# One routine of single super-blocks for the two convolutions, the end of propagation and the attention pass

**Trace summary.** One profiled execution on the slowest core, in us unless ns is written; L12 is line 12 of the kernel. 1 busy time (PEld: TensorE's weight loads), 2 busy tenths in 40 slices (PEclk: granted clock), 3 DMA queues, 4 the chain that ended last, 5 costly groups with the idle time before them and its releaser, 6 DMA issues. The chain is left out here.

```text
span 10582.0 us, 157976 instructions
## 1 busy us (share of the span) xinstructions
PE 7116.8 (67%) x25992; PEld 4415.7 (42%) x25992; DVE 6007.6 (57%) x9104; ACT 4035.7 (38%) x8299; POOL 7249.8 (69%) x7212
## 2 busy tenths in 40 slices
PE   6823344666767676767676767653777888777798
PEld 3412222343444454545454545442433434333476
DVE  6723588787445444544454445443775444455698
ACT  3511122455333333333333333320554434355566
POOL 5767787565777677767776777777665767655466
PEclk9955566777777677767776767655888999999765
DMA  6676677787222222222222222233776767677532
GB/s 104 119 96 120 158 218 212 214 236 206 75 72 76 70 77 71 77 70 77 71 76 70 77 70 77 72 97 95 211 216 191 221 202 229 207 228 226 164 118 88
DMA packets 1147387, 1415.83 MB, mean 134 GB/s; under 512 B 533184, under 2 KB 780334, under 8 KB 1147115
## 3 DMA queue, kind: packets, MB, share of 16 engines
q1 hardware_dynamic: 641963, 932.55, 30.4%
q0 software_dynamic: 230208, 229.98, 11.1%
q10 hardware_dynamic: 275056, 251.76, 7.8%
HBM read 886.03 MB, written 560.78 MB: 137 GB/s over the span
## 5 line engine op out<-in xcount | busy, mean ns | idle before, releaser
L916 POOL DMA_INDIRECT G<-tab,idx_src_gl x3600 | 3436.3, 955 | 1325.9 <-issue 1064.0
L949 DVE TENSOR_TENSOR_SCAN ST<-K,ST,psT 64x512 f32<-64x512 bf16 x900 | 1144.1, 1271 | 575.6 <-PE psT L998 519.4
L998 PE MATMUL psT<-ident,M 128*64 128x128 f32 x3600 | 759.7, 367 | 791.7 <-issue 704.9
L1303 POOL DMA_INDIRECT G<-tab,idx_src_gl x800 | 979.3, 1224 | 361.2 <-issue 243.9
L1706 POOL DMA_INDIRECT G<-tab,idx_src_gf x800 | 788.9, 986 | 465.8 <-issue 245.4
L998 PEld LDWEIGHTS psT<-ident,M 128*64 128x64 f32 x3600 | 506.6, 148 | 1022.0 <-issue 933.2
L931 DVE TENSOR_TENSOR M<-G,a_src 128x256 f32<-128x256 f32 x900 | 355.1, 424 | 744.7 <-DMA G<-tab,idx_src_gl 735.7
L1896 DVE TENSOR_TENSOR_SCAN ST<-KW,ST,psG 64x512 f32<-64x512 bf16 (+1 forms) x300 | 384.8, 1283 | 611.1 <-ACT psG L1819 565.4
L1005 PEld LDWEIGHTS psB<-ident,ST 64*128 64x128 f32 x3600 | 499.3, 210 | 430.3 <-issue 430.3
L1005 PE MATMUL psB<-ident,ST 64*128 64x64 f32 x3600 | 635.5, 309 | 58.4 <-issue 58.4
L1303 POOL DMA_INDIRECT G<-tab,idx_src_gf x400 | 468.2, 1170 | 249.2 <-PE psT L1339 128.8
(11 more groups left out here) (287 smaller groups left out, 16837.4 us busy)
## 6 DMA issues: line engine op xcount, KB each, us to landing
tab<-SR ACTq DMA_DIRECT2D x550, 256.0 KB
X<-state_X SPq DMA_DIRECT2D x199, 512.0 KB, 3.6
TOT<-totT SPq DMA_DIRECT2D x300, 256.0 KB, 5.1
G<-tab,idx_src_gl POOLq DMA_INDIRECT x4800
state_X<-XO SPq DMA_DIRECT2D x150, 512.0 KB
K<-maskF SPq DMA_DIRECT2D x450, 128.0 KB
tab<-SR SPq DMA_DIRECT2D x200, 256.0 KB
XS<-state_X SPq DMA_DIRECT2D x100, 512.0 KB, 7.0
```

What stands on the lines that cost most here:

```text
L916: nc.gpsimd.indirect_dma_start(out=G[0:r, u, q, :], out_offset=None, in_=tin[:, :], in_offset=bass.IndirectOffsetOnAxis(ap=idx_src_gl[0:r, ...
L949: nc.vector.tensor_tensor_scan(out=ST[:, u, h * HALF:(h + 1) * HALF], data0=K[:, u, h * HALF:(h + 1) * HALF], data1=psT[h][0:D, :], initia ...
L998: last = nc.tensor.transpose(psT[h][0:D, :].rearrange("f (p j) -> f j p", j=QJ)[:, j, :], M[:, h * QJ + j, :], ident[:])
L1303: nc.gpsimd.indirect_dma_start(out=G[0:r, u, q, D:P], out_offset=None, in_=tab[tab_in][:, :], in_offset=bass.IndirectOffsetOnAxis(ap=idx_a ...
```

**Old kernel.**

| What | Before |
|---|---|
| median of 3 runs | 10573.76 us |
| profiled execution, its time / its span | 10583.76 us / 10582.0 us |
| PE, PEld, DVE, ACT, POOL busy over the span | 7116.8, 4415.7, 6007.6, 4035.7, 7249.8 us |
| first convolution (gcn1), reverse | 1176 to 1868 us of the span |
| second convolution (gcn2), forward | 1868 to 2611 |
| end of propagation (appnp_end), reverse | 7368 to 8062 |
| update 0 and update 1 | 8062 to 8659 and 8659 to 9213 |
| attention pass (attend), forward | 9213 to 9910 |
| moved by DMA | 1415.83 MB, mean 134 GB/s |

**Reference program.**

```python
edge_index = jnp.stack([src, dst])
x = _layernorm(x + _L0_gnn_ref(x, edge_index, W1, b1, W2, b2))        # two GCN convolutions
x = _layernorm(x + _L1_gnn_ref(x, src, dst))                          # 10 propagation steps
x = _layernorm(x + _L2_gnn_ref(x, edge_index, edge_attr_16, ...))     # 3 message/update layers
x = _layernorm(x + _L3_gnn_ref(x, W_lin, b_lin, W_out, b_out, src, dst))  # attention over edges

# one convolution of the first stage
h = x @ W
msgs = h[src] * norm[:, None]
out = segment_sum(msgs, dst, num_segments=n) + b      # then relu
# one propagation step of the second
agg = segment_sum((h * norm_src[:, None])[src], dst, num_segments=n)
h = (1.0 - ALPHA) * (agg * norm_dst[:, None]) + ALPHA * h0
# attention
att = relu(concatenate([features[src], features[dst]], -1) @ W_lin.T + b_lin)
ex = exp(att - segment_max(att, dst)[dst])
alpha = ex / segment_sum(ex, dst)[dst]
```

**Modification.**

`node_pass` is removed, and `node_steps` takes gcn1, gcn2, appnp_end and attend. Every pass is written out by single super-blocks, without a loop and without values in registers for the waits. Except in gcn2, loads and gathers have four buffers where they had two (and attend, too, had two). The two halves of a super-block are gathered side by side, so that four transposes of 128 x 128 turn what took eight in `node_pass`. The sum of aggregate and state is made by two matmuls into one bank; the multiplication by the row factor stands behind the matrix and works in PSUM; the skip term is added by a matmul with the scaled centring matrix; in gcn2 and attend a maximum scan spreads the totals, which were masked and then summed in gcn2. In gcn1 ScalarE copies the state to be stored out of PSUM. The stores of rows and totals are issued from ScalarE's queue in place of SyncE's (attend stored its totals from there before, too). In attend one load of the mask serves both scans. `finish_pass`, the updates and the propagation passes stay as they are.

```diff
--- before.py
+++ after.py
@@ -1123,470 +1123,6 @@
-        def node_pass(kind, direction, tab_in=None, tab_out=None, tot_in=None, tot_out=None,
-                      x_in=None, x_out=None, skip=None, layer=0, B_res=None):
...
@@ -1937,6 +1473,571 @@
+        def node_steps(kind, direction, tab_in, tab_out, tot_in, tot_out, x_in, x_out, skip=None, layer=0, B_res=None):
+            gcn1, gcn2, last_, attend = (kind == k for k in ("gcn1", "gcn2", "appnp_end", "attend"))
+            normed, signed = not gcn1, gcn1 or last_
+            idx_all = idx_src_gl if direction == "R" else idx_src_gf
+            hs = halves(direction)
...
+            DEPTH = 2 if gcn2 else 4
...
+                G = sbt("G", [P, DEPTH, QJ, 2, D])
+                K, TOT, X = deep("K", bf16), deep("TOT"), deep("X")
+                AG, XO, ST = two("AG"), two("XO"), two("ST")
+                R = deep("R") if not attend else None
+                XS = deep("XS") if skip else None
+                AT = deep("AT") if last_ else None
+                grown = sbt("grown", [P, P]) if last_ else None
+                Y, SD = (sbt("Y", [P, SUP]), sbt("SD", [P, SUP])) if normed else (None, None)
+                MG = sbt("MG", [P, SUP]) if gcn2 else None
+                SR = sbt("SR", [P, 2, 2 * QJ, D]) if not attend else None
+                psT = [pst(f"psT{s}") for s in range(2)]
+                if gcn1:
+                    psMs = [[pst(f"psM{s}{h}") for h in range(2)] for s in range(2)]
+                    psV = [pst(f"psV{h}") for h in range(2)]
+                else:
+                    psM, psG, psV = ([pst(f"{n}{h}") for h in range(2)] for n in ("psM", "psG", "psV"))
...
+                    for n in range(NS):
+                        d, o, p = n % DEPTH, n - DEPTH, place(n)
+                        wait(sp, "agg_d", o, 1)
+                        if attend:
+                            wait(sp, "scanned", o, 1)
+                        kp = P if attend else D
+                        sp.dma_start(K[0:kp, d, :], spread(mask_dram[direction], p, kp)).then_inc(lands("maskl", n), 16)
+                        sp.dma_start(TOT[low, d, :], sup(totT[tot_in], p)).then_inc(lands("tot", n), 16)
+                        wait(sp, x_used, o, 1)
+                        sp.dma_start(X[:, d, :], sup(st[x_in], p)).then_inc(lands("state", n), 16)
+                        if not attend:
+                            r = "ndst" if last_ else "dis"
+                            wait(sp, r_used, o, 1)
+                            sp.dma_start(R[0:D, d, :], spread(rows[r + "_d"], p, D)).then_inc(lands("row", n), 16)
+                            sp.dma_start(R[D:P, d, :], spread(rows[r + "_s"], p, D)).then_inc(lands("row", n), 16)
+                        if skip:
+                            wait(sp, "cent", o, 1)
+                            sp.dma_start(XS[:, d, :], sup(st[skip], p)).then_inc(lands("skipped", n), 16)
+                        if o >= 0:
+                            x_store(o)
...
+                def _(pool):
+                    for n in range(NS):
+                        r = rows_of(place(n))
+                        if n == 0:
+                            pool.wait_ge(S["carry_ok"], 1 + CREDIT)
+                        if n >= DEPTH:
+                            pool.wait_ge(S["flipped"], n - DEPTH + 1 + CREDIT)
+                        for h in range(2):
+                            for j in range(QJ):
+                                c = (place(n) * 2 + h) * QJ + j
+                                nc.gpsimd.indirect_dma_start(
+                                    out=G[0:r, n % DEPTH, j, h, :], out_offset=None, in_=tab[tab_in][:, :],
+                                    in_offset=bass.IndirectOffsetOnAxis(ap=idx_all[0:r, c:c + 1], axis=0),
+                                ).then_inc(gathered(n), 16)
+                def _(pe):
+                    def flips(n):
+                        pe.wait_ge(gathered(n), 32 * QJ * (n // DEPTH + 1))
+                        wait(pe, "agg_s", n - 2, 1)
+                        if gcn2 and n >= 2:
+                            pe.wait_ge(S["b_read"], n - 2 + 1 + CREDIT)
+                        for j in range(QJ):
+                            last = nc.tensor.transpose(psT[n % 2][:].rearrange("f (p j) -> f j p", j=QJ)[:, j, :],
+                                                       G[:, n % DEPTH, j, :, :].rearrange("p h d -> p (h d)"), ident[:])
+                        last.then_inc(S["flipped"], 1)
+
+                    def mm(n, i):
+                        h = hs[i]
+                        if gcn1:
+                            wait(pe, "v0", n, i)
+                            wait(pe, "scanned", n - 2, i)
+                        else:
+                            landed(pe, "state", n)
+                            wait(pe, "relu", n - 1, i)
+                            if gcn2:
+                                wait(pe, "read", n - 2, i)
+                        wait(pe, "agg_d", n, i)
+                        wait(pe, "agg_s", n, i)
+                        w1, w2 = {"gcn1": (W1b[:], W1b[:]), "gcn2": (W2b[:], W2b[:])}.get(
+                            kind, (Wu1[:, layer, :], Wu2[:, layer, :]))
+                        nc.tensor.matmul(bank(n, h)[:], w1, X[:, n % DEPTH, cols(h)], start=True, stop=False)
+                        nc.tensor.matmul(bank(n, h)[:], w2, AG[:, n % 2, cols(h)], start=False, stop=True).then_inc(S["mm"], 1)
+
+                    def skip_mm(n, i):
+                        h = hs[i]
+                        landed(pe, "state" if last_ else "skipped", n)
+                        wait(pe, "x", n - 1, i)
+                        w, t = {"appnp_end": (grown, X), "gcn2": (center2, XS), "attend": (center, XS)}[kind]
+                        nc.tensor.matmul(psG[h][:], w[:], t[:, n % DEPTH, cols(h)], start=True, stop=False)
+
+                    def centre(n, i):
+                        h = hs[i]
+                        wait(pe, "y" if last_ else "relu", n, i)
+                        nc.tensor.matmul(psG[h][:], center[:], Y[:, cols(h)], start=False, stop=True).then_inc(S["cent"], 1)
+
+                    def variance(n, i):
+                        h = hs[i]
+                        wait(pe, "sq", n, i)
+                        wait(pe, "scanned" if attend else "ln", n - 1, i)
+                        nc.tensor.matmul(psV[h][:], avg[:], Y[:, cols(h)], start=True, stop=True).then_inc(S["var"], 1)
+
+                    def attr_mm(n, i):
+                        h = hs[i]
+                        landed(pe, "attr", n)
+                        wait(pe, "read", n - 1, i)
+                        nc.tensor.matmul(psM[h][:], We[:, layer, :], AT[:, n % DEPTH, cols(h)], start=True, stop=False)
+
+                    def msg_mm(n, i):
+                        h = hs[i]
+                        wait(pe, "x", n, i)
+                        if attend:
+                            wait(pe, "ln", n, i)
+                        nc.tensor.matmul((psV if attend else psM)[h][:], WlT[:] if attend else Wm[:, layer, :],
+                                         XO[:, n % 2, cols(h)], start=attend, stop=True).then_inc(S["msg_mm"], 1)
...
+                    for n in range(NS + 1):
+                        now, more = n < NS, n + 1 < NS
...
+                        if last_:
+                            if n > 0:
+                                backs(n - 1, 1)
+                            if now:
+                                both(centre, n)
+                                both(variance, n)
+                            if more:
+                                flips(n + 1)
+                            if now:
+                                both(attr_mm, n)
+                                both(msg_mm, n)
+                            if more:
+                                both(skip_mm, n + 1)
+                            if now:
+                                backs(n, 0)
+                        if attend:
+                            if now:
+                                both(centre, n)
+                                both(variance, n)
+                            if more:
+                                flips(n + 1)
+                            if now:
+                                both(msg_mm, n)
+                            if more:
+                                both(mm, n + 1)
+                                both(skip_mm, n + 1)
...
+                    def relu_msg(n, i):
+                        p = (psV if attend else psM)[hs[i]]
+                        b = BL if attend else BM + layer
+                        wait(act, "msg_mm", n, i)
+                        nc.scalar.activation(p[:], p[:], ACT.Relu, bias=bias[:, b:b + 1]).then_inc(S["msg"], 1)
...
+                    def store_rows(n):
+                        wait(act, "read", n, 1)
+                        act.dma_start(tab_rows(tab[tab_out], place(n)),
```

(99 more changed lines are left out.)

669 lines of the change are left out of this document (278 added, 391 removed).

**After the run.** New time over old: 0.9925, so faster.

The time fell from 10576.97 us (median of 4 runs) to 10500.08 us (median of 4, 10494.45 to 10502.48). The ratio is 0.9925, with a 95% interval of 0.9913 to 0.9938. The direction was forecast, the size was not: 295 us were expected, and 77 came.

What follows compares the result with a forecast made beforehand. Issue and DMA traffic were to limit the four changed passes. Savings of 80 (gcn1), 55 (gcn2), 75 (appnp_end) and 85 us (attend), together 295 with all else unchanged, gave 10280 us, 8 times in 10 between 10130 and 10430.

Steps and rivals of the forecast that it cites:

- the issue of gathers and DMA traffic: Four changed passes: what limits them once deeper buffers let gathers and loads run ahead; DMA bytes hardly change.
- falls to 690, saving 55: gcn2: with two buffers and the most bytes, 169 MB, the pass goes from 743 to 690 us.
- 245 GB/s: gcn2: the DMA rate it should hold after the change, against 228 GB/s before.
- 610 us forecast: gcn1: pass length after the change, of which gathers plus the gap are 600 us; saves 80.
- The cheaper gather: gcn1: a gather takes about 1.2 us instead of 1.34; update 1 shows 1.00.
- The share of time in which VectorE is busy: gcn1 against update 1: VectorE busy 568 against 259 us, set beside gathers of 1.34 against 1.00 us.
- 612 forecast: attend: pass length after the change, from 151 MB less 6 for the mask; saves 85 us.
- The 237 GB/s: attend: the DMA rate assumed after the change, which gives 612 us.
- 620 forecast: appnp_end: pass length after the change, from moving 144 MB; saves 75 us.
- the 233 assumed: appnp_end: the DMA rate in GB/s assumed after the change, which gives 620 us.
- The fear that one bank per stage ties the blocks into a chain: Four passes: 2 us for each of 200 super-blocks beyond vanished gains makes 10970 us, half 10770; slower had chance 0.04.

**Why the direction was right and the size wrong.**

**Main cause.** The prediction said that the issue of gathers and DMA traffic would limit the four passes, and it put no price on TensorE, to which the change gave more matmuls. That step failed. TensorE had come onto the path of three of the passes, and in the two convolutions part of its matmuls ran at half clock after its waits. The savings of gcn1, gcn2, appnp_end and attend were forecast at 80, 55, 75 and 85 us and came at 38, minus 71, 81 and 27: 75 us for 295, with the shortfall in gcn2 (126), attend (58) and gcn1 (42). The direction held because the three gains outweighed the loss of gcn2.

With matmuls added whose product nobody reads, in the stretches in which TensorE had idled for 2.6 us (gcn2) and 4.7 us (gcn1) of a super-block, the kernel took 10322.42 us instead of 10500.08. gcn1 fell from 654 to 556 us and gcn2 from 829 to 752, and the granted clock rose from 0.76 and 0.87 to 0.97 and 0.98. The 98 us of gcn1 are more than its whole shortfall; the 77 us of gcn2 are part of its 126, and the place of one copy in ScalarE's order accounts for about 40 more. In attend the two matmuls a block that the change uses for the skip term account for 43 of the 58.

**How the clock showed.** After a wait of 2.6 us in gcn2 one or two matmuls of 512 columns took 1.7 to 2.0 us each, and after 4.7 us in gcn1 the next two took 2.04 and 1.91. With the wait in gcn2 brought down to 1.3 us nearly all took 1.0 to 1.1: the levels of 1.2 and 2.4 GHz. The Trainium skill, "TensorE: Matmul & The Clock Gate", Part 1, says that the throttled state is the default and that activity releases it; by that rule, useless work pays where real work must wait, and the run with added matmuls agrees. The kernel before had even lower clocks (0.62 in gcn1, 0.75 in gcn2). There VectorE and GpSimd had more to do than TensorE (568, 535 and 287 us busy of 692 in gcn1), which suggests that slow matmuls cost less, but no run added matmuls to that kernel.

**gcn2: "falls to 690, saving 55" was wrong in sign.** It went from 758 to 829 us. The step that failed was to price it by DMA, at 245 GB/s; it moved 206. The pass is a ring, in which each operation waits for the one before it, and the first of a block waits for the last of the block before: ScalarE's copy of the next block's aggregate, the matrix, VectorE's row factor, relu, centring, square, variance, roots, row copies, and only behind them the next copy. Moving that copy ahead of the squares, and nothing else, brought the pass to 712 us and the kernel to 10381.82 us, with DMA at 240 GB/s. Of these 117 us the clock is about 77, by the run with added matmuls, in which that copy stayed where it was, and the order the remaining 40. Two rivals fell: adding state and aggregate on VectorE to spare a tenth of TensorE's records gave 839 us, since the wait grew to 3.4 us and the clock fell to 0.75; moving the relus ahead of another copy on ScalarE left 828 us, since the centring matmul that uses them stood behind other work in TensorE's queue.

**gcn1: 610 us forecast, 654 measured.** The cheaper gather was right in its sign, and the gain was undersized: 1.2 us was assumed, and one went from 1.33 to 0.99 us, while part of VectorE's work moved from SBUF to PSUM. The Trainium skill, "GPSIMD Engine Reference", section 1 (Specifications), says that GpSimd shares its SBUF interfaces with VectorE and contends with VectorE's instructions that have two SBUF inputs; the trace agrees, though no run here isolated it, and the gathers' layout and the loop changed as well. The share of time in which VectorE is busy, from which the cheaper gather was argued, does not decide it: with the added matmuls VectorE was busy for 507 of 556 us, a larger share than the 568 of 692 before, and a gather took 1.00 us. What failed was that gather issue would stay the bound. TensorE waited 4.7 us for VectorE's scan, ran the two matmuls of the first half at half clock, and VectorE then waited 2.1 us for the second half. With the added matmuls that wait was 0.2 us and the pass took 556 us, and there GpSimd issued without a wait for buffers: the bound that was forecast came only in that run.

**attend: 612 forecast, 666 measured.** The missed term is TensorE's: the two skip matmuls of a block take 1.9 us, and the next centring matmuls stood behind them while their data lay ready. The 237 GB/s from which the 612 us were worked out came at 216. With the skip term added on VectorE again the pass took 623 us and the kernel 10462.26 us.

**appnp_end: 620 forecast, 640 measured.** Its saving came out nearly as said, 81 us (720 to 640) for 75, and DMA moved 231 GB/s for the 233 assumed. That is partly luck: the start of 694 us and its 144 MB were read from a window 26 us too short, so that the level is off by 20 us, and no run shows that DMA set this pass. TensorE's clock rose here from 0.81 to 0.97; what that was worth was not isolated.

**The fear that one bank per stage ties the blocks into a chain** was named in the prediction as the strongest way to a slower kernel. It was the right shape for gcn2, but it was given as one price, 2 us, on all 200 blocks of the four passes. In gcn2 the pass cost 1.4 us a block against before; in the other three passes the gains outweighed it.

**What to carry to other kernels.**

Before moving an operation from VectorE to TensorE, write down the order of every in-order queue for one block and look for the ring: an operation that the next block needs first (here a copy) and that stands behind the last step of this one can cost its whole wait each time. Price TensorE at both clocks: here the matmuls behind a longer wait in each block took up to twice as long, so that a tenth fewer gained nothing and added ones gained 178 us. Where passes are parted by barriers, measure them from a mark that each of them has, and price each one by its own stretch.

**What was not expected of the hardware.**

Useless matmuls made the program 1.7% faster (10500.08 to 10322.42 us). A tenth fewer records in gcn2 reduced TensorE's busy time by only 5% (673 to 641 us), while the clock fell from 0.87 to 0.75. And DMA, taken for nearly full at 218 to 228 GB/s, moved 260 GB/s in gcn1 with the added matmuls, once the engines kept up.
